# Attribute rows of 20 rather than 28 values in three buffers, the radial rows fetched later, and block words, penalties and the first normalization moved off VectorE

**Profile.** How to read it: one execution, slowest core, us unless ns; L and a number is a source line. 1 busy time by engine, 2 the same in 40 slices (tenths; PEclk the granted TensorE clock), 3 DMA queues, 4 the chain that set the end, 5 groups by cost and what they waited for, 6 DMA issues and landing times.

```text
span 2139.9 us, 36110 instructions
## 1 busy us (share of the span) xinstructions
PE 1617.8 (76%) x8603; PEld 1274.0 (60%) x8603; DVE 1758.9 (82%) x5233; ACT 1100.1 (51%) x2852; POOL 964.6 (45%) x949
## 2 busy tenths in 40 slices
PE   3666658999999988454877768778377878888876
PEld 2323238888888975343767767667355555555555
DVE  8999997998998987787687787886777778777776
ACT  1777766887997963110433424245444444444443
POOL 3100001111221210477777777770057777777772
PEclk8787779999999998675878879799678877778787
DMA  6555568877886871334233332320022222222221
GB/s 205 171 169 175 169 191 307 298 264 256 311 307 252 321 265 62 105 84 104 75 75 69 77 73 73 75 65 1 31 71 54 54 55 55 54 55 53 56 56 47
DMA packets 168049, 280.38 MB, mean 131 GB/s; under 512 B 23921, under 2 KB 137208, under 8 KB 158002
## 3 DMA queue, kind: packets, MB, share of 16 engines
q1 hardware_dynamic: 133392, 193.71, 27.5%
q0 software_dynamic: 33216, 83.52, 13.9%
q10 hardware_dynamic: 1250, 0.86, 0.2%
HBM read 224.22 MB, written 53.79 MB: 130 GB/s over the span
## 4 chain that ended last, share of the span: by engine, by line
POOL 32%; DVE 13%; issue 11%; PE 11%; ACT 1%; DMA 1%; DVEq 0%; POOLq 0%; ACTq 0%
POOL G L725 19%; POOL AT L713 6%; POOL SCR L713 4%; PE PS L1953 3%; POOL EI L713 2%; PE PS L1954 2%; PE PS L1929 1%; DVE HOT_R L1211 1%; POOL G L713 1%; PE PS L1844 1%; DVE GROUPED_R L1226 1%; DVE GROUPED_R L1220 1%; DVE SCR L1385 1%; PE PS L1729 1%; PE PS L1905 0%
## 5 line engine op out<-in xcount | busy, mean ns | idle before, releaser
L725 POOL DMA_INDIRECT G<-table,src_idx x415 | 409.1, 986 | 167.2 <-issue 125.2
L2060 PE MATMUL PS<-SCR,OH 128*128 128x256 f32 x830 | 285.9, 510 | 107.1 <-DVE SCR L1682 106.8
L2060 PEld LDWEIGHTS PS<-SCR,OH 128*128 128x128 f32 x830 | 203.9, 255 | 161.5 <-DVE SCR L1682 121.9
L702 POOL DMA_INDIRECT HOT_R<-group_table,EI x56 | 62.0, 1106 | 515.9 <-PE PS L1850 260.6
L1844 PE MATMUL PS<-ALL_R 128*128 128x256 f32 (+3 forms) x2025 | 266.1, 288 | 24.5 <-DVE small L1190 9.4
L1929 PE MATMUL PS<-RX,OH 128*128 x830 | 176.2, 368 | 133.6 <-DVE SCR L1385 83.6
L1844 PEld LDWEIGHTS PS<-ALL_R 128*128 128x128 f32 (+1 forms) x2025 | 251.1, 190 | 27.4 <-issue 11.5
L713 POOL DMA_INDIRECT AT<-table,src_idx x208 | 218.2, 1049 | 63.4 <-issue 61.9
L1929 PEld LDWEIGHTS PS<-RX,OH 128*128 128x128 f32 x830 | 147.0, 245 | 164.7 <-issue 160.2
L918 ACT COPY SCR<-PS 128x640 f32<-128x640 f32 x83 | 57.5, 692 | 290.2 <-PE PS L2035 290.2
L1804 PE MATMUL PS<-HOT_R,GROUPED_R 128*119 128x448 f32 x776 | 183.2, 376 | 9.5 <-DVE G L1231 9.0
(11 more groups left out here) (420 smaller groups left out, 3856.9 us busy)
## 6 DMA issues: line engine op xcount, KB each, us to landing
ALL_R<-adjacency SPq DMA_DIRECT2D x72, 1600.0 KB, 7.3
adjacency<-ALL_R SPq DMA_DIRECT2D x26, 1600.0 KB, 7.3
AT<-dst_in_block SPq DMA_DIRECT2D x103, 128.0 KB, 3.1
G<-table,src_idx POOLq DMA_INDIRECT x463, 2.5
AT<-table,src_idx POOLq DMA_INDIRECT x208
table<-RX SPq DMA_DIRECT2D x10, 320.0 KB, 2.7
radial_rows<-SCR SPq DMA_DIRECT2D x4, 512.0 KB, 4.7
SCR<-table,src_idx POOLq DMA_INDIRECT x111
```

The lines of the kernel that those rows point to most:

```text
L725: pool.indirect_dma_start(G[:, p, q, :], None, tables[i], bass.IndirectOffsetOnAxis(ap=src_idx[:, VB * k + q:VB * k + q + 1], axis=0)).the ...
L2060: ins = pe.matmul(PS[:, q, 0:MSG], OH[:, p, q, :], view(SCR, M_AT + (p * VB + q) * MSG, [[1, MSG]]), start=True, stop=True)
```

**Starting point.**

| | before |
|---|---|
| time, median of 3 runs | 2138.17 us |
| the profiled execution's own time | 2141.69 us |
| its span in the profile | 2139.9 us |
| VectorE busy | 1758.9 us (82%) |
| TensorE busy | 1617.8 us (76%) |
| ScalarE busy | 1100.1 us (51%) |
| GpSimd busy | 964.6 us (45%) |
| `src_hot` on VectorE (L1165) | x590, 252 ns each, 148.8 us |
| `key_hot` on VectorE (L1166, larger form) | x474, 320 ns each, 151.8 us |
| build matmuls on TensorE (L1791, larger form) | x474, 417 ns each, 132.4 us |
| GpSimd idle ahead of its gathers of the next stage (L702) | 515.9 us, off the path |

**Reference program.**

```python
h = jnp.maximum(_layernorm(x), 0.0)                    # the first norm
x = x + _L0_gnn_ref(h, src, dst)                       # 3 rounds of h + mean of h[src] over dst
h = jnp.maximum(_layernorm(x), 0.0)
x = x + _L1_gnn_ref(h, edge_index, edge_attr_16, ...)  # means of the attributes by src and by dst, MLP
h = jnp.maximum(_layernorm(x), 0.0)
x = x + _L2_gnn_ref(h, edge_index, ...)                # attention over the edges
h = jnp.maximum(_layernorm(x), 0.0)
x = x + _L3_gnn_ref(h, edge_attr_4, edge_attr_8, ...)  # edge_attr_4: 4 rows; edge_attr_8: the radial part
```

**Modification.** The attribute rows are gathered with 20 of the 28 values an edge, into three buffers instead of two. The radial values are gathered by a second pass of GpSimd, during the build, and stored by it. GpSimd also packs the block words, makes the marks and the penalties (`invalid_neg`), and converts the indices. VectorE's norm is split into `moments` and `scales`; the scales are asked for at visit 12 of the build. ScalarE normalizes all 25 blocks, one after each pair copy from pair 8 on, and clears two pairs of banks before the last fills and the other two after them.

```diff
...
 N_ATTR = 16 + 4 + 8
+TURNED = 20
+ATTR_RING = 3
 LAYERS = 3
...
 ACT_GROUPS = 3
+NORM_FROM = 8
+SCALED_AT = 12
 SUBW = 16
...
-        attr_rows = view(SCR, 0, [[N_ATTR * P, 2], [1, N_ATTR * P]])
+        def attr_rows(g):
+            return view(SCR, g % ATTR_RING * TURNED * P, [[1, TURNED * P]])
+        last_blocks = view(HB, 3120, [[1, NB]], 1).bitcast(I32)
+        RADIAL_IN_AT = HIGH0_AT + 4 * NSRC
+        assert ATTR_RING * TURNED * P <= 7688 and RADIAL_IN_AT + 8 * P <= 7688
...
             sp.dma_start(rowi[:, 2 * NT:2 * NT + VW], block_of_visit.rearrange("g v -> (g v)").rearrange("(o n) -> o n", o=1)).then_inc(s("blocks_in"), 16)
-            def store_radial_rows(g):
-                sp.wait_ge(s(f"attrs_in{g % 2}"), 16 * (g // 2 + 1))
-                sp.dma_start(radial_rows[g * P:(g + 1) * P, :], view(SCR, (g % 2) * N_ATTR * P + 20 * P, [[1, 8 * P]])).then_inc(s(f"radial_rows_stored{g % 2}"), 16)
-            for g in range(2):
-                store_radial_rows(g)
             sp.wait_ge(s("kinds_ready"), 1)
...
                              view(RX, 20 * P + g * P // 2, [[1, P // 2]]).bitcast(mybir.dt.int16)).then_inc(s("near_stored"), 16)
-            for g in range(2, VG):
-                store_radial_rows(g)
             sp.wait_ge(s("fill_copied_act"), N_FILL)
...
+            def pack_block_words():
+                B0 = 2 * NT
+                word, shifted = block_words[:], last_blocks
+                pool.wait_ge(s("blocks_in"), 16)
+                pool.tensor_copy(word, view(begins, B0, [[VB, NB]], 1).bitcast(I32)).then_inc(s("words_packed"), 1)
+                for q in range(1, VB):
+                    pool.tensor_scalar(shifted, view(begins, B0 + q, [[VB, NB]], 1).bitcast(I32), float(32 ** q), None, ALU.mult).then_inc(s("words_packed"), 1)
+                    pool.wait_ge(s("words_packed"), 2 * q)
+                    if q < VB - 1:
+                        pool.tensor_tensor(word, word, shifted, ALU.add).then_inc(s("words_packed"), 1)
+                        pool.wait_ge(s("words_packed"), 2 * q + 1)
             pool.wait_ge(s("pairs_found"), 1)
...
                 at = bass.IndirectOffsetOnAxis(ap=tvi[:, g:g + 1], axis=0)
-                if g >= 2:
-                    pool.wait_ge(s("fill_turned"), 5 * (g - 1))
-                    pool.wait_ge(s(f"radial_rows_stored{g % 2}"), 16 * (g // 2))
-                pool.indirect_dma_start(view(SCR, (g % 2) * N_ATTR * P, [[1, N_ATTR * P]]), None, edge_attrs, at).then_inc(s(f"attrs_in{g % 2}"), 16)
+                if g == ATTR_RING:
+                    pack_block_words()
+                    pool.wait_ge(s("fill_turned"), 5)
+                pool.indirect_dma_start(attr_rows(g), None, edge_attrs, at).then_inc(s(f"attrs_in{g % ATTR_RING}"), 16)
+            pool.wait_ge(s("valid_made"), 1)
+            starts, valid = (view(HB, i * VG * P, [[P, VG], [1, P]]) for i in (2, 3))
+            pool.tensor_tensor(view(RX, 4 * P, [[5 * P, VG], [1, P]]), starts, valid, ALU.mult).then_inc(s("marks_made"), 1)
+            pool.tensor_scalar(invalid_neg[:], valid, 1.0, BIG, ALU.subtract, ALU.mult).then_inc(s("marks_made"), 1)
             pool.memset(wr1_s[:], 0.0).then_inc(s("radial_zeroed"), 1)
-            pool.wait_ge(s("idx_made"), 1)
-            for i in range(2):
-                pool.wait_ge(s(f"radial_rows_stored{i}"), 32)
+            pool.wait_ge(s("fill_copied_act"), N_FILL)
+            pool.tensor_copy(view(EI, 2 * VW + 3, [[VB, NB]]).bitcast(I32), view(EI, 2 * VW + 3, [[VB, NB]])).then_inc(s("idx_made"), 1)
+            pool.tensor_copy(src_idx[:], EI[:, 0, 0:NV + 1]).then_inc(s("idx_made"), 1)
+            pool.wait_ge(s("idx_made"), 2)
             for c in range(4):
...
             pool.dma_start(group_table.rearrange("(c p) n -> p c n", p=P), view(SCR, HIGH0_AT, [[NSRC, 4], [1, NSRC]])).then_inc(s("groups_stored"), 16)
+            for g in range(VG):
+                at = bass.IndirectOffsetOnAxis(ap=tvi[:, g:g + 1], axis=0)
+                pool.indirect_dma_start(view(SCR, RADIAL_IN_AT, [[1, 8 * P]]), None, edge_attrs, at, element_offset=TURNED * P).then_inc(s("radial_in"), 16)
+                pool.wait_ge(s("radial_in"), 16 * (g + 1))
+                pool.dma_start(radial_rows[g * P:(g + 1) * P, :], view(SCR, RADIAL_IN_AT, [[1, 8 * P]])).then_inc(s("radial_rows_stored"), 16)
+                pool.wait_ge(s("radial_rows_stored"), 16 * (g + 1))
             pool.wait_ge(s("groups_stored"), 16)
...
-                to = H0[:, :, 0:D] if n == 0 else H
-                if n:
-                    deviation(n)
+                deviation(n)
                 act.wait_ge(s("norm_scales"), n + 1)
                 for b in range(4 * ACT_GROUPS):
-                    ins = act.activation(to[:, b, :], X[:, b, :], ACT.Relu, bias=small[:, 2, b:b + 1], scale=small[:, 5, b:b + 1])
+                    ins = act.activation(H[:, b, :], X[:, b, :], ACT.Relu, bias=small[:, 2, b:b + 1], scale=small[:, 5, b:b + 1])
                     if b % 4 == 3:
...
             copy_fills(KINDS_AT, LAST_ATTRS)
-            deviation(0)
+            zeros2 = view(zeros_b, 0, [[0, 2], [1, KEYS]])
+            def clear_banks(first, last):
+                for j in range(first, last):
+                    act.copy(banks(j), zeros2).then_inc(s("banks_zeroed"), 2)
+            act.wait_ge(s("fill_copied_act"), KINDS_END)
+            clear_banks(0, 2)
             copy_fills(LAST_ATTRS, N_FILL)
             act.wait_ge(s("fill_copied_act"), N_FILL)
-            zeros2 = view(zeros_b, 0, [[0, 2], [1, KEYS]])
-            for j in range(BANKS // 2):
-                act.copy(banks(j), zeros2).then_inc(s("banks_zeroed"), 2)
-            norm_part(0)
+            clear_banks(2, 4)
+            deviation(0)
+            def norm_block(b):
+                if b == 0:
+                    act.wait_ge(s("norm_scales"), 1)
+                    act.wait_ge(s("marks_made"), 2)
+                    act.wait_ge(s("words_packed"), 2 * VB - 1)
+                act.activation(H0[:, b, 0:D], X[:, b, :], ACT.Relu, bias=small[:, 2, b:b + 1], scale=small[:, 5, b:b + 1]).then_inc(s("normed_act"), 1)
...
                     act.copy(banks(j), zeros2).then_inc(s("banks_zeroed"), 2)
+                if NORM_FROM <= j < NORM_FROM + NBLK:
+                    norm_block(j - NORM_FROM)
...
                     return view(self_score, 6 * b, [[1, 6]]) if b < 16 else view(node_max, 6 * (b - 16), [[1, 6]])
-                return view(RX, XL_AT + 6 * b, [[1, 6]])
-            def norm(n):
-                to = H0[:, :, 0:D] if n == 0 else H
-                mean_var = view(RX, XL_AT + 6 * NBLK, [[2, NBLK], [1, 2]])
+                return view(node_max, 6 * b, [[1, 6]]) if n == 0 and b < 16 else view(self_score, 6 * (b - 16), [[1, 6]]) if n == 0 else view(RX, XL_AT + 6 * b, [[1, 6]])
+            def moments_of(n):
+                return view(self_prob, 0, [[2, NBLK], [1, 2]]) if n == 0 else view(RX, XL_AT + 6 * NBLK, [[2, NBLK], [1, 2]])
+            def moments(n):
+                mean_var = moments_of(n)
                 if n != 1:
...
                 dve.tensor_scalar(small[:, 3, :], mean_var[:, :, 1], LN_EPS, None, ALU.add).then_inc(s("var_ready"), 1)
+            def scales(n):
                 dve.wait_ge(s("std_ready"), n + 1)
                 done(dve.reciprocal(small[:, 5, :], small[:, 4, :]))
-                dve.scalar_tensor_tensor(small[:, 2, :], mean_var[:, :, 0], -1.0, small[:, 5, :], ALU.mult, ALU.mult).then_inc(s("norm_scales"), 1)
+                dve.scalar_tensor_tensor(small[:, 2, :], moments_of(n)[:, :, 0], -1.0, small[:, 5, :], ALU.mult, ALU.mult).then_inc(s("norm_scales"), 1)
+            def norm(n):
+                moments(n)
+                scales(n)
+                mean_var = moments_of(n)
                 for b in range(4 * ACT_GROUPS, NBLK):
-                    ins = dve.tensor_scalar(to[:, b, :], X[:, b, :], mean_var[:, b, 0:1], small[:, 5, b:b + 1], ALU.subtract, ALU.mult)
+                    ins = dve.tensor_scalar(H[:, b, :], X[:, b, :], mean_var[:, b, 0:1], small[:, 5, b:b + 1], ALU.subtract, ALU.mult)
                 done(ins)
-                rest = to[:, 4 * ACT_GROUPS:NBLK, :]
+                rest = H[:, 4 * ACT_GROUPS:NBLK, :]
                 dve.tensor_scalar(rest, rest, 0.0, None, ALU.max).then_inc(s("normed_dve"), 1)
...
-            dve.wait_ge(s("blocks_in"), 16)
-            B0 = 2 * NT
-            done(dve.tensor_copy(block_words[:], view(begins, B0, [[VB, NB]], 1).bitcast(I32)))
-            for q in range(1, VB):
-                done(dve.tensor_scalar(rowi[:, 0:NB], view(begins, B0 + q, [[VB, NB]], 1).bitcast(I32), 5 * q, None, ALU.logical_shift_left))
-                done(dve.tensor_tensor(block_words[:], block_words[:], rowi[:, 0:NB], ALU.bitwise_or))
             dve.wait_ge(s("ids_in"), 16 * VG)
...
             dve.tensor_scalar(sixteenth, group, 11, None, ALU.arith_shift_right)
```

(33 more changed lines are left out.)

**Estimate beforehand.** VectorE's gapless one-hot build was taken as the bound, so its start sets the time: 72.3 - 61.7 - 1.6 + 0.3, about 9 us less, with 0 to 2 us for normed blocks; predicted 2129.5 us, range 2123.5 to 2136.

**Effect.** New time over old: 0.9962, so close to no change.

The changed kernel takes 2129.13 us (median of 16 runs) against 2136.57 us before (16 runs, the three of the first measurement among them). The ratio is 0.9962, 95% interval 0.995 to 0.9973: about 8 us (6 to 11), or 0.4%, faster. The forecast was 2129.5 us.

The account below looks back on a forecast made before the run.

Parts of the forecast that it names:

- VectorE's statistics start near 46 us, the build near 53 us: VectorE ahead of the build: without block words (2.3 us) and two operations (1.1 us), statistics from 49.44, build from 64.95 us.
- VectorE does 12 visits by 57.7 us and then stands to about 61 us for the root: Early build: VectorE waits for ScalarE's square root of the norm, behind fill copies and clears; visit 12 near 61.7 us.
- About 1.6 us of loss beside GpSimd comes after visit 12: VectorE's visits slowed by GpSimd's compares: of 2.4 us lost, 1.6 us after visit 12, before the change 0.3 us.
- The 25 normed blocks on ScalarE reach VectorE with 0 to 2 us: Build: about 10 us of blocks between ScalarE's pair copies, delaying VectorE by 0 to 2 us thanks to ScalarE's slack.
- The path to the other side, ScalarE falling behind by 10 us: Build: banks reach TensorE late, VectorE waits 10 us and more for one-hot buffers, ending about 2141 us; slower given 0.05.

**Why the prediction was right, and where its steps were off.**

The main cause is as forecast: the build of the adjacency is bound by VectorE, and VectorE could start on it 10.1 us earlier (first one-hot at 54.86 instead of 64.95 us). The end of the build moved 9.1 us (301.16 to 292.07 us) and the time by 0.38% of 2136.57 us, 8.1 us; forecast were 8.7 us of time. Undoing one thing at a time shows it. With the scales asked for before the first visit VectorE stood 5.12 us and the build ended at 295.86 us. With the attribute rows handled as before it stood 9.62 us, the end was 298.42 us and the ratio to the kernel before 0.9989 (0.9979 to 0.9999). With the attribute rows changed and nothing else the end was 300.03 us and the ratio 0.9994 (0.9984 to 1.0004). Both intervals lie above that of the whole change (0.995 to 0.9973). Both parts together are worth 5.2 us more than the sum of each alone: the early attribute rows bring the root of the norm in time, and the new order is what makes use of that.

That the time came within 0.4 us of the forecast is in part luck. The forecast went from 2138.17 us, the median of three runs; from the 2136.57 us of 16 runs the same gain would have given 2127.9 us, 1.2 us below the 2129.13 us measured. And inside the sum errors of up to 3 us cancelled, as follows.

Step by step:

- *VectorE's statistics start near 46 us, the build near 53 us.* Off by 2 us: 48.00 and 54.86 us. Taking the block words off VectorE gave 1.9 us instead of 2.3 us (the ids' cast starts at 38.74 instead of 40.61 us), and the kinds, two operations shorter, took 9.26 us instead of 8.83 us, as GpSimd now works beside them: the scaling of `RX` at 44.62 us took 1.38 us, against 0.43 us in the kernel before. The prediction took the moved operations as free. In the run with the attribute rows as before, GpSimd made its marks later, the same operation took 0.43 us, and the statistics started at 46.32 us.
- *VectorE does 12 visits by 57.7 us and then stands to about 61 us for the root.* This step failed, in both halves. The visits took 6.90 us instead of 4.7 us, since GpSimd's index casts and compares began at 56.78 us, and the root was ready at 59.93 us. VectorE asked at 61.76 us and did not stand at all. The start, 1.9 us late, and the slower visits, 2.2 us, took the place of a stall of 3.3 us: visit 12 started at 62.35 us, forecast 61.7 us. That the two nearly agree is luck.
- *About 1.6 us of loss beside GpSimd comes after visit 12, where in the kernel before only 0.3 us did.* The rest of the build from visit 12 took 229.7 us against 228.8 us in the kernel before, 0.9 us more where 1.3 us were forecast. With the compares taken out, the first 12 visits took 1.65 us less and the rest 0.8 us less: 2.4 us in all, the loss that the prediction had read from the kernel before, but two thirds of it ahead of visit 12 and not behind.
- *The 25 normed blocks on ScalarE reach VectorE with 0 to 2 us.* They reach it with nothing: VectorE had no wait from 52 to 300 us, and from visit 40 on its loop took 217.83 us, against 217.86 us in the kernel before.
- *The path to the other side, ScalarE falling behind by 10 us*, did not come about. TensorE's waits for ScalarE's bank clears rose from 10.9 to 29.9 us and VectorE, with its ring of 20 one-hot buffers ahead of TensorE, saw none of it. The rise is not shown to be the blocks': of the 29.9 us 21.8 us came after the last block, and with the attribute rows changed alone, without any block in the build, the waits came to 25.7 us. What caused it is open.
- *A nearer danger was not seen:* a DMA that GpSimd issues during the build can be held until VectorE pauses. In the changed kernel the eight issues of the radial pass took 0.57 to 1.31 us each. With GpSimd's compares (the four that make the group table) taken out, one of its radial stores took 224.16 us to issue and the kernel 2166.93 us; with the radial stores then given to SyncE, one of its gathers took 41.09 us and the kernel 2152.42 us, each in one execution.

**What to carry to other kernels.**

Where one engine is full for a whole stage, look at when it can start and at each wait inside; here 10 us earlier at the start were 9 us at the end, and 12.3 us of work moved to ScalarE, which had slack, cost VectorE no wait. When a start waits for two chains that end close together, shortening one shows little (1.1 and 2.7 us here) until the other is shortened too (9.1 us). Work moved to GpSimd is not free to VectorE (one operation beside it took 1.38 us instead of 0.43 us). DMAs that VectorE waits for later look safer when they are not issued by GpSimd beside an unbroken run of VectorE operations; this rests on two executions, and no run tried the whole radial pass on another engine.

**What the runs showed of the hardware.**

A pair of one-hots took 0.396 us on VectorE while GpSimd was quiet (in the kernel before five visits start between 298.78 and 300.76 us). Beside GpSimd's casts and compares many of the one-hots, otherwise 0.25 and 0.32 us long, took 0.55 to 0.68 us; four compares of together 5.76 us cost VectorE 2.4 us. By the Trainium skill, page "SBUF — State Buffer", section "Who interferes with whom", VectorE operations of a kind that can take both ports lock out GpSimd, and the reverse, for the length of an instruction. The longer one-hots of this trace agree with it in that the two engines hinder each other, but not in the length: each compare took 1.40 to 1.51 us, and no one-hot beside them took more than 0.68 us.

The surprise was the other direction. While VectorE ran one-hots without a gap, GpSimd's issue of one DMA lasted 224.16 us, ending 0.13 us after VectorE's last one-hot, and in another run 41.09 us, ending 0.8 us after VectorE's first pause. The same page, section "SBUF: two separate sides", says that the descriptors of a DMA from GpSimd can't be written while VectorE holds the ports; the two runs agree with it, but show the issue held across some 1100 and some 200 one-hots and not for one instruction. In the changed kernel, with the same loop, such issues passed in about 1 us, and so did the eight with the scales asked for first and the eight with the attribute rows changed alone (0.57 to 1.28 us). What decides between the two is open: the variants differ in when GpSimd's issues fall against VectorE's loop, and no run varied that alone. None of the 16 timed runs of the changed kernel showed a time that would fit a hold to the end of the build (2120.32 to 2134.05 us). A shorter one could pass unseen: the radial rows of the changed kernel are last issued at 109.17 us and VectorE needs them only at 292.07 us.
